# Window scores in blocks of 32 queries by 96 keys, a fourth tile of parts, a norm moved, and the step loop written out

### What is the reference?

```python
# local attention: queries in blocks of W = 64, keys of the block and of the one before
Kw = jnp.concatenate([Kp[:, :, :-1], Kp[:, :, 1:]], axis=3)
base = (j > i) & (j <= i + W)                # i: query in the block, j: key, 0..127
sc = jnp.einsum('bhnid,bhnjd->bhnij', Qb, Kw) / np.sqrt(D)
sc = jnp.where(mask, sc, -jnp.inf)
p = jax.nn.softmax(sc, axis=-1)
out = jnp.einsum('bhnij,bhnjd->bhnid', p, Vw)
...
x = x + ga * attention(layernorm(x) * (1 + ca) + sa)
x = x + gb * experts(layernorm(x) * (1 + cb) + sb)
```

### What was edited?

Scores with queries on partitions go in blocks of 32 queries by 96 keys, 16 blocks per head in four column strips of 32, in place of 8 blocks of 64 by 128; the mask matmul is made four times per head, 32 columns of weights by 384, in place of twice with 64 by 512. The maximum reads 384 columns. There is a fourth tile of parts. The norm of the next x (first_norm) is done at the end of slot 6 in place of its head; gate_quotients moves from slot 9 to slot 8, and in middle steps second_norm follows it there; weigh_values comes before scores_k of its slot. The middle steps are written out. Two tiles give up SBUF: the block of zeros that blanks the experts' input has 206 columns in place of 515, so that a row is written in more, shorter pieces, and mod_rows lies in the tile rows.

```diff
+QB = 32
+SEEN = W + QB
...
-GATES = 9
+GATES = 8
...
-            mask_q = sb("mask_q", [P, NT, P], BF16)
+            mask_q = sb("mask_q", [P, NT, SEEN], BF16)
...
-            zero = sb("zero", [P, ROW])
+            ZC = 206
+            zero = sb("zero", [P, ZC])
...
-                    sp.dma_start(xs_d[i * ZERO_ROWS * P:(i + 1) * ZERO_ROWS * P, :].rearrange("(p r) d -> p r d", p=P),
-                                 zero[:, :].unsqueeze(1).to_broadcast([P, ZERO_ROWS, ROW])).then_inc(slots_zeroed, 16)
+                    block = xs_d[i * ZERO_ROWS * P:(i + 1) * ZERO_ROWS * P, :].rearrange("(p r) d -> p (r d)", p=P)
+                    n = ZERO_ROWS * ROW // ZC
+                    sp.dma_start(block.rearrange("p (n c) -> p n c", n=n),
+                                 zero[:, :].unsqueeze(1).to_broadcast([P, n, ZC])).then_inc(slots_zeroed, 16)
...
-            mod_rows = sb("mod_lines", [B * 4 * KD, P])
+            mod_rows = rows[0:B * 4 * KD, 0, 0:P]
...
-            parts = [sb(f"parts{i}", [P, 3, S], BF16) for i in range(3)]
+            parts = [sb(f"parts{i}", [P, 3, S], BF16) for i in range(4)]
...
-                run("mid", 1, 1)
-                with run.engine.Fori(0, (B - 4) // 2) as i:
-                    run("mid", i * 2 + 2, 0)
-                    run("mid", i * 2 + 3, 1)
-                run("mid", B - 2, 0)
+                for s in range(1, B - 1):
+                    run("mid", s, s % 2)
...
-                        for a in range(2):
-                            mm(r[64 * a:64 * a + 64, :], ident_b[:, 64 * a:64 * a + 64], mask_q[:, :, :], start=True, stop=False,
+                        for a in range(P // QB):
+                            mm(r[QB * a:QB * a + QB, 0:NT * SEEN], ident_b[:, QB * a:QB * a + QB], mask_q[:, :, :], start=True, stop=False,
                                skip_group_check=True)
-                        for w in range(NB):
-                            t, a = divmod(w, 2)
-                            last = mm(r[64 * a:64 * a + 64, t * P:(t + 1) * P], q_st[p][0:KS_ROWS, h, w * W:(w + 1) * W],
-                                      k_st[p][0:KS_ROWS, h * S + w * W:h * S + w * W + 2 * W], start=False, stop=(w == NB - 1), skip_group_check=True)
+                        for w in range(S // QB):
+                            t, a = divmod(w, P // QB)
+                            last = mm(r[QB * a:QB * a + QB, t * SEEN:(t + 1) * SEEN], q_st[p][0:KS_ROWS, h, w * QB:(w + 1) * QB],
+                                      k_st[p][0:KS_ROWS, h * S + w * QB:h * S + w * QB + SEEN], start=False, stop=(w == S // QB - 1),
+                                      skip_group_check=True)
...
+                            if slot in (4, 8, 12, 16):
+                                weigh_values(s, c, slot // 4 - 1)
                             if slot < H:
                                 scores_k(s, c, slot)
-                            if slot in (4, 8, 12, 16):
-                                weigh_values(s, c, slot // 4 - 1)
...
-                        copied = stack_in[PBEFORE[m]]
-                        if m == 3:
-                            act.wait_ge(copied.sem, copied.at(b, len(QPART)))
-                        elif not is0(b):
-                            act.wait_ge(copied.sem, copied.at(b - 1, len(QPART)))
-                        nc.scalar.activation(parts[PB[m]][:, 0, :], r[:, :], ACT.Copy, scale=scale).then_inc(p1_ready.sem, 1)
+                        if not is0(b):
+                            act.wait_ge(stack_in[m].sem, stack_in[m].at(b - 1, len(QPART)))
+                        nc.scalar.activation(parts[m][:, 0, :], r[:, :], ACT.Copy, scale=scale).then_inc(p1_ready.sem, 1)
...
-                        v.tensor_reduce(nmx[:, :, h], S1[n % 2][:, :].rearrange("p (t j) -> p t j", t=NT),
+                        v.tensor_reduce(nmx[:, :, h], S1[n % 2][:, 0:NT * SEEN].rearrange("p (t j) -> p t j", t=NT),
                                         AX_X, ALU.max, negate=True).then_inc(s1_free.sem, 1)
...
                             gate_quotients(s + 1, 1 - c)
+                            if kind == "mid":
+                                second_norm(s - 1)
...
-                        b = norm_batch(kind, s, slot, NORM1 + 1)
-                        if b is not None:
-                            first_norm(b)
+                        if kind == "pro" and slot == 0:
+                            first_norm(0)
...
-                            if slot == NORM2 + 1:
+                            if slot == NORM2 + 1 and kind != "mid":
                                 second_norm(s - 1)
...
+                    def tail(kind, s, c, slot):
+                        b = norm_batch(kind, s, slot, NORM1 + 1)
+                        if b is not None and not is0(b):
+                            first_norm(b)
```

More of the change, by code:

```diff
@@ L288, in adaln_moe_kernel @@
             shapes_f = pr_t[:, 2:4, :].rearrange("p q s -> p (q s)")
-            see_q, see_k, tri_f = shapes_f[:, 0:P], shapes_f[:, P:P + W], shapes_f[:, 2 * P:3 * P]
+            see_q, see_k, tri_f = shapes_f[:, 0:SEEN], shapes_f[:, P:P + W], shapes_f[:, 2 * P:3 * P]
             see_r = shapes_f[:, 4 * P:6 * P].rearrange("p (t n) -> p t n", t=NT)
@@ L317, in adaln_moe_kernel @@
             rest_ready = sig("rest_ready", 4)
-            PB, PBEFORE = (0, 1, 2, 0), (3, 1, 2, 0)
             stack_in = [sig(f"stack_in{m}", len(QPART), 16) for m in range(4)]
@@ L348, in adaln_moe_kernel @@
             weights_hi, weights_lo, pv_blank = sem("weights_hi"), sem("weights_lo"), sem("pv_blanked")
-            N_SHAPES = 16
+            N_SHAPES = 20
             def by_row(w_):
@@ L387, in adaln_moe_kernel, with __init__ @@
             class Run:
-                def __init__(self, engine, jobs, head=None):
-                    self.engine, self.jobs, self.head = engine, jobs, head
+                def __init__(self, engine, jobs, head=None, tail=None):
+                    self.engine, self.jobs, self.head, self.tail = engine, jobs, head, tail
                 def __call__(self, kind, s, c):
@@ L404, in __call__ @@
                                 fn(Job(kind, s, name), b, p, int(what[-1]) if what[-1].isdigit() else 0)
+                        if self.tail is not None:
+                            self.tail(kind, s, c, slot)
             def seen_latents(t):
@@ L784, in head @@
                             act.wait_ge(sem("mod_transposed"), 1)
-                            nc.scalar.activation(mod_rows[:, :], PV[0:B * 4 * KD, 0:P], ACT.Copy).then_inc(sem("mod_rows_ready"), 1)
+                            nc.scalar.activation(mod_rows, PV[0:B * 4 * KD, 0:P], ACT.Copy).then_inc(sem("mod_rows_ready"), 1)
                         if kind == "pro" and slot == 1:
@@ L792, in head @@
                             act.wait_ge(shapes, N_SHAPES)
-                            nc.scalar.activation(mask_q[:, :, :], bc(see_q.unsqueeze(1), [P, NT, P]), ACT.Copy).then_inc(masks_spread, 1)
+                            nc.scalar.activation(mask_q[:, :, :], bc(see_q.unsqueeze(1), [P, NT, SEEN]), ACT.Copy).then_inc(masks_spread, 1)
                             nc.scalar.activation(mask_k[:, :, :], bc(see_k.unsqueeze(1), [P, NB, W]), ACT.Copy).then_inc(masks_spread, 1)
@@ L866, in part_rest @@
                             dve.wait_ge(p3_ready.sem, p3_ready.at(b, m - 1))
-                        v.scalar_tensor_tensor(rest[m % 2][:, :], r[:, :], scale, parts[PB[m]][:, 0, :], ALU.mult,
+                        v.scalar_tensor_tensor(rest[m % 2][:, :], r[:, :], scale, parts[m][:, 0, :], ALU.mult,
                                                ALU.subtract).then_inc(rest_ready.sem, 1)
                         dve.wait_ge(rest_ready.sem, rest_ready.at(b, m + 1))
-                        v.tensor_copy(parts[PB[m]][:, 1, :], rest[m % 2][:, :]).then_inc(p2_ready.sem, 1)
+                        v.tensor_copy(parts[m][:, 1, :], rest[m % 2][:, :]).then_inc(p2_ready.sem, 1)
                     def job_Q(job, b, p, m):
@@ L1100, in set_blanks @@
                         dve.wait_ge(masks_spread, 2)
-                        v.memset(mask_q[0:64, 0, 0:W], BIG)
+                        v.memset(mask_q[0:QB, 0, 0:W], BIG)
+                        v.memset(mask_q[QB:2 * QB, 0, 0:QB], BIG)
                         v.memset(mask_k[0:64, 0, :], BIG).then_inc(masks_ready, 1)
@@ L1158, in head @@
                                     modulate(dve, v, s - 1)
+                    def tail(kind, s, c, slot):
+                        b = norm_batch(kind, s, slot, NORM1 + 1)
+                        if b is not None and not is0(b):
+                            first_norm(b)
                     prelude()
                     steps(Run(dve, {"T": job_T, "Q": job_Q, "K": job_K, "GK": job_GK, "GV": job_GV, "R": job_R,
-                                    "RO": job_RO, "LT": job_LT, "WO": job_WO, "LG": job_LG, "LOC": job_LOC}, head))
```

(11 more changed lines are left out.)

### Where does the old version spend its time?

One profiled execution on the slowest core, in us unless ns is written; L12 is line 12 of the kernel. 1 busy time (PEld: TensorE's weight loads), 2 busy tenths in 40 slices (PEclk: granted clock), 3 DMA queues, 4 the chain that ended last, 5 costly groups with the idle time before them and its releaser, 6 DMA issues. The chain is left out here.

```text
span 841.2 us, 20786 instructions
## 1 busy us (share of the span) xinstructions
PE 703.4 (84%) x7703; PEld 595.8 (71%) x7765; DVE 581.2 (69%) x1544; ACT 343.5 (41%) x722; POOL 346.1 (41%) x350
## 2 busy tenths in 40 slices
PE   5587897898898878898898877419999999999992
PEld 4465666666576667576677666309999999999992
DVE  7766686887978856977876856426775775775751
ACT  3213343434434333434344334115654654664540
POOL 2202124335325314324324334012576577577573
PEclk9879899999999979999998999758999999999997
DMA  8664836746045126146144241538466666666310
GB/s 207 178 184 115 240 98 184 168 134 189 33 130 162 54 78 184 38 127 171 53 114 132 83 140 54 169 101 258 162 221 205 217 209 206 221 202 204 117 59 25
DMA packets 91208, 122.48 MB, mean 146 GB/s; under 512 B 8814, under 2 KB 74953, under 8 KB 91123
## 3 DMA queue, kind: packets, MB, share of 16 engines
q1 hardware_dynamic: 84466, 103.42, 42.2%
q0 software_dynamic: 6656, 17.89, 5.7%
HBM read 64.31 MB, written 28.45 MB: 110 GB/s over the span
## 5 line engine op out<-in xcount | busy, mean ns | idle before, releaser
L806 ACT ACTIVATE p_t<-bank 128x512 f32<-128x512 f32 x128 | 76.2, 598 | 126.9 <-PE bank L640 126.6
L1582 DVE SCALAR_TENSOR_TENSOR h_l<-bank,h_h 128x320 fp32r<-128x320 f32 x128 | 62.5, 488 | 77.2 <-ACT h_h L1543 72.8
L992 DVE TENSOR_REDUCE nmx<-bank 128x4 f32<-128x512 f32 x128 | 83.9, 686 | 17.4 <-PE bank L609 16.6
L1171 POOL TENSOR_TENSOR parts<-rest,parts 128x512 bf16<-128x512 f32 x32 | 37.3, 1164 | 141.3 <-DVE parts L870 141.3
L1466 PE MATMUL bank<-h_h,w_h 128*128 128x320 f32 x256 | 80.7, 315 | 0.8 <-issue 0.4
L1466 PE MATMUL bank<-xt_h,w_h 128*128 128x320 f32 x256 | 80.2, 313 | 1.4 <-DVE xt_l L1577 1.4
L1466 PE MATMUL bank<-xt_l,w_h 128*128 128x320 f32 x256 | 79.9, 312 | 0.0
L1466 PE MATMUL bank<-xt_h,w_l 128*128 128x320 f32 x256 | 79.9, 312 | 0.0
L1466 PE MATMUL bank<-h_l,w_h 128*128 128x320 f32 x256 | 79.1, 309 | 0.0
L1466 PE MATMUL bank<-h_h,w_l 128*128 128x320 f32 x256 | 79.0, 309 | 0.0
L605 PE MATMUL bank<-mask_q,ident_b 128*64 128x512 bf16 x256 | 54.9, 425 | 21.8 <-DVE nmx L992 18.9
(11 more groups left out here) (231 smaller groups left out, 1882.7 us busy)
## 6 DMA issues: line engine op xcount, KB each, us to landing
q_stack_or_weights<-in_L_ffn_w SPq DMA_DIRECT2D x32, 1024.0 KB, 7.0
q_stack_or_weights<-parts SPq DMA_DIRECT2D x96, 128.0 KB, 2.6
k_stack<-parts SPq DMA_DIRECT2D x96, 128.0 KB, 2.4
expert_in<-zero SPq DMA_DIRECT2D x10, 1030.0 KB, 11.5
residual<-expert_in SPq DMA_DIRECT2D x16, 259.0 KB
xin<-in_L_attn_x SPq DMA_DIRECT2D x8, 512.0 KB, 3.8
rows<-in_L_attn_x SPq DMA_DIRECT2D x8, 512.0 KB, 4.1
out_rows<-rows SPq DMA_DIRECT2D x8, 512.0 KB, 3.4
```

What stands on the lines that cost most here:

```text
L806: nc.scalar.activation(p_t[slot % NPT][:, :], S2[slot % 2][:, :], ACT.Exp).then_inc(exp_ready.sem, 1)
L992: v.tensor_reduce(nmx[:, :, h], S1[n % 2][:, :].rearrange("p (t j) -> p t j", t=NT), AX_X, ALU.max, negate=True).then_inc(s1_free.sem, 1)
L1171: g.tensor_tensor(parts[PB[m]][:, 2, :], rest[m % 2][:, :], parts[PB[m]][:, 1, :], ALU.subtract).then_inc(p3_ready.sem, 1)
L1582: v.scalar_tensor_tensor(h_l[:, m, :], UP[m % NU][:, 0:CAP], 0.0, h_h[:, m, :].bitcast(F32), ALU.max, ALU.subtract).then_inc(h_split.sem, 1)
```

### How long did it take before?

| what | value |
|---|---|
| time, median of 3 runs (lowest, highest) | 842.38 us (841.83, 843.91) |
| the profiled execution: time, span of its trace | 842.92 us, 841.2 us |
| busy over the span: PE, PEld, DVE, ACT, POOL | 703.4, 595.8, 581.2, 343.5, 346.1 us |
| mean granted clock of PE over the span | 0.934 |
| 200 to 320 us (two middle steps): PE, DVE, ACT, POOL busy | 101.27, 92.19, 44.36, 40.41 us |
| the same stretch: granted clock, share of the DMA engines | 0.94, 0.34 |
| 630 to 841 us (experts): PE, DVE, ACT, POOL busy | 195.32, 129.81, 102.75, 134.93 us |
| take_max, L992 DVE, one instruction (128 instructions in all) | 686 ns (83.9 us) |
| mask matmuls of scores_q, L605 PE, 128x512 (256 in all) | 425 ns (54.9 us) |
| score matmuls of scores_q, L609 PE, 96x128 (1024 in all) | 229 ns (53.6 us) |
| granted clock from 302.90 to 304.10 us, from 315.10 to 316.70 us | 0.50, 1.00 |

### Faster or slower?

New time over old: 0.9638, so faster.

The changed kernel takes 813.16 us (median of four runs, 811.02 to 814.60), against 842.66 us before: 0.9638 of the time, 95% interval 0.9607 to 0.9669, 29.5 us less. The forecast was 820 us, between 802 and 835. Nearly all of it is gained in the attention: the first expert matmul starts at 537.46 us in place of 565.33, and the experts are as long as before (275.4 and 275.9 us).

A forecast was written before the change was run, and what follows sets the result against it. The prediction took PE to pace the attention and bound the untouched experts. Its terms, 6 + 5 + 8 + 4 + 2 = 25 us, were cut to 22 us for waits that only move, giving 820 us, range 802 to 835.

The forecast's parts named there:

- The tile's term: Attention steps: a fourth tile of parts removes ScalarE's 11.2 us behind the stack copies; 0.5 us a step on PE's path, 4 us.
- The moved norm: First local transpose: its reciprocals and products come earlier, removing most of PE's 10.6 us wait behind them; 8 us.
- The scores: Window masks and scores on four column strips: 0.05 us less a head, 0.8 us a step; 6 us in the sum.
- one after the other at 2.4 GHz: Slower case, window scores: strips do not overlap, 1.28 us a head in place of 0.43, about 925 us; slower had chance 0.06.
- The maximum: DVE's maximum over window scores: falls from 686 ns to about 0.55 us; half of PE's 11.2 us waits counted, 5 us.
- The loop: Middle steps without the loop: DVE's 4.6 us stop at 300 us goes, and PE loses about 2 us there.

### Why the forecast of 820 us held, and which of its steps did not

**The main cause is the fourth tile together with the new orders in slot 8.** The orders are value matmuls placed ahead of the key scores, and the gate quotients and the second norm moved together. With only tile and orders put into the kernel before (and the SBUF room that the tile needs) the time falls from 842.7 to 828.8 us. The tile alone gives 847.0 us, no gain. Taken out of the changed kernel, the tile costs 19 to 21 us (831.8 us) and the orders 10 us (822.7 us). The orders without the tile, and the single moves among them, were not tried. The reason is slot 8 of a step, where three chains meet: PE's own work, DVE's norms behind ScalarE's parts, and SyncE's 21 copies, the last of which PE needs there. With three tiles ScalarE stood some 5 us for the copies and DVE 3.4 us behind it, and PE 2.12 us behind DVE. With four, PE only arrives earlier at the end of SyncE's chain (a wait of 3.37 us). With the three copies of the row maxima issued some 4 us earlier, and no new orders, the kernel with the tile took 833.6 us: that wait was gone from the middle steps, and a part of it had moved on to DVE's latent keys. Once value matmuls are done in PE's wait, the freed time counts; that the quotients do the same in a wait of DVE is argued, not shown.

**The tile's term was the wrong size.** The prediction gave it 4 us because ScalarE is half idle. But each engine does its list in order: while ScalarE stood, DVE stood behind it, and taken out of the changed kernel the tile costs 19 to 21 us. Its worth can't be given by itself either: in the old order what follows the first step is only 3.4 us shorter with it (447.4 against 450.8 us), and the longer start takes more than that away.

**The orders had no term.** The prediction does not mention that weigh_values, gate_quotients and second_norm move, and undoing it costs 10 us. The moves fill a wait that the other parts of the change open. The trace of the kernel before shows that wait in one place: in five middle steps PE waited some 2.1 us for DVE's product and met SyncE's chain at its end, but in the sixth, where it did not wait for DVE, it waited 2.09 us for the copy of the row maxima.

**The moved norm was credited with another part's gain.** It was to save 8 us, since PE waited 10.6 us behind the product that comes after it. That wait is gone, but the tile alone had already shrunk it from 2.12 to 0.36 us a step, and what the norm took off the rest went into the wait for the maxima's copy (14.7 us from 100 to 560 us in the changed kernel, 7.1 with the norm put back). With the norm alone put back the time is 817.5 us, 4 us more by the medians and 8 by the ratios, while two steps in the middle are 54.45 and 54.73 us long, as in the changed kernel. The execution that was traced was the fastest, 813.9 us; where the 4 to 8 us of the others lie stays open.

**The scores were right in mechanism, and near in sum by errors that cancel.** Strips of 32 columns do work side by side: a head's 3072 columns take 0.35 us, where one after the other at 2.4 GHz they would take 1.28 us, an estimate. The Trainium skill, TensorEngine Tiling (Array Packing), Key Properties, says that different tiles can load weights and multiply in parallel; the trace agrees. The maximum fell to 553 ns as forecast. But the gain of a head was taken as 0.05 us and is 0.12: the time before, halved from rows at the slow clock, was put at 0.43 us and is 0.47, and the sixteen score matmuls take 0.17 us and not 0.22. That is 15 us less work of PE, where 6 had been forecast, while PE's waits behind the maxima only fell from 11.2 to 9.1 us, where 5 us had been forecast. Scores and maximum together had 11 us in the sum and are worth 7 to 9 (820.1 us with the blocks of 64 by 128 back), so some of PE's shorter work is lost to other waits; which ones was not shown.

**The loop was undersized.** It had 2 us, and costs 8 to 11 (821.6 us with the loop back). The stop at the jump was seen; that PE runs at a lower clock around it was in the trace too (steps of 65.07 and 61.93 us at mean clocks of 0.94 and 0.93, beside 59.94 at 1.00) and was left out.

**The room for the tile had no term, and it costs the start.** To make room, the zeros that blank the experts' input go out in pieces of 206 columns in place of 515, and mod_rows lies in the tile rows. Prologue and first step together take 4.9 us more (108.72 against 103.86), at DMA shares of 0.77 and 0.68 against 0.76 and 0.59. They take 108.7 to 114.1 us in the traces of all ten kernels that have these two, the changed one among them, and every other part of the change, the fourth tile too, is undone in at least one of them. From 58 to 128 us PE waits 3.5 to 13.0 us for the copies of the row maxima in these ten, and not at all in the kernel before. The zero blocks go out from 41 to 155 us, and they take longer to land (first the kernel before, then the changed one, median us last):

```profile
expert_in<-zero SPq DMA_DIRECT2D x10, 1030.0 KB, 11.5
...
expert_in<-zero SPq DMA_DIRECT2D x10, 1030.0 KB, 13.0
```

SyncE's longest issue of one is 4.65 us in place of 2.67. The shorter zero pieces are the likely cause; as they and mod_rows were not put back one by one, which of the two it is was not shown.

The sum came out close by luck in its parts: the 8 us put down to the norm stood in for what tile and orders gave together, and the loop's larger gain paid for the longer start. Measured, tile and orders give 13 us (their longer start taken off), the scores 7 to 9, the loop 8 to 11 and the norm 4 to 8. That is 32 to 41 together for the 29.5 found, so the parts overlap and can't simply be added.

### What carries over to other kernels?

When engines do fixed lists in order, ask of each wait that goes which chain ends next at the same place, the queue of the DMA issues among them; a buffer more is worth little if PE only meets the next one earlier. Work that needs nothing should stand in front of the instruction that waits, not behind it: here that turned a tile with no gain into 13 us, and kept PE's clock at 1.00 in the step compared. The room for a buffer has a price too: here the start became 4.9 us longer. A term that is argued from one wait should be checked against the other parts of the change that shorten the same wait, or it is counted twice.

### What was not expected of the hardware?

SyncE spends 0.6 to 0.8 us on the issue of each copy between tiles (128 KB each, and 8 KB each for the last three), so that 21 of them fill 15 us, a quarter of a step. No wait shows between them in the timeline: the issuing itself is the chain.

Sixteen matmuls of 96 columns over four strips start within 0.17 us, 10.6 ns apart on average; within one strip that makes about 42 ns (four times 10.6). The Trainium skill, TensorE: Matmul & The Clock Gate, Wait — 56ns, not 53.3ns?, says that starts are never less than about 25 ns apart. Across strips this trace shows less than half of that, and the measurement decides.

A wait of PE cost more than itself. In the kernel before with the fourth tile alone, PE stood 3.4 us in a step; its granted clock went from 1.00 to 0.50 (1.2 GHz) while it stood, stayed there in its first work afterwards, and then went back to 1.00. In that step PE was busy 53.84 us. With the new orders, where it stood 1.27 us at this place and the clock stayed at 1.00, the same work took 50.23 us.
